# A two-block vision tower on one core: the last block divided by token halves, part of the low parts moved between engines, waits of the experts moved, the embedding split per block

**Trace summary.** The page is one execution under the profiler, slowest core; times in us unless marked ns, Lnnn a source line. Parts: engine busy times, 40 slices in busy tenths (PEclk is TensorE's granted clock), DMA queues, the critical chain, the costliest instruction groups (busy, mean ns, idle before and its releaser), DMA issues.

```text
span 354.4 us, 7795 instructions
## 1 busy us (share of the span) xinstructions
PE 329.8 (93%) x3322; PEld 308.6 (87%) x3322; DVE 218.0 (62%) x372; ACT 197.8 (56%) x327; POOL 144.7 (41%) x99
## 2 busy tenths in 40 slices
PE   6969999999999999999999989999999998895994
PEld 6947877889998999999999979999999998884794
DVE  2684214555564687676739584849394987548385
ACT  4662232756645684565776564646565563543681
POOL 3060001385442332736655537465564874000031
PEclk9998999999999999999999999999999999999699
DMA  8933560003000521586746475655656320000001
GB/s 288 395 124 108 148 241 0 2 6 122 4 2 4 178 75 51 195 282 198 221 141 229 148 217 170 194 193 181 202 171 252 104 75 20 3 3 2 1 0 68
DMA packets 30499, 44.42 MB, mean 125 GB/s; under 512 B 1587, under 2 KB 19315, under 8 KB 30333
## 3 DMA queue, kind: packets, MB, share of 16 engines
q1 hardware_dynamic: 27868, 39.89, 34.4%
q0 software_dynamic: 960, 2.43, 2.1%
q10 hardware_dynamic: 1632, 1.57, 1.4%
HBM read 38.22 MB, written 5.49 MB: 123 GB/s over the span
## 4 chain that ended last, share of the span: by engine, by line
PE 71%; DVE 13%; ACT 8%; issue 3%; DMA 2%; SPq 1%; ACTq 0%; POOL 0%; DVEq 0%
PE ps L1451 19%; PE ps L1453 18%; PE ps L1452 18%; PE ps L1483 3%; DVE c_region L907 3%; DMA w_stage<-in_w_v 2%; PE ps L1582 2%; PE ps L1609 2%; DVE w_lo L907 2%; PE ps L1476 2%; PE ps L1567 1%; DVE s_region L1246 1%; ACT w_hi L633 1%; ACT c_region L768 1%; DVE v_region L1195 1%
## 5 line engine op out<-in xcount | busy, mean ns | idle before, releaser
L1451 PE MATMUL ps<-c_region,w_hi 128*128 128x256 f32 (+2 forms) x320 | 95.1, 297 | 2.7 <-DVE c_region L907 1.5
L1453 PE MATMUL ps<-c_region,w_lo 128*128 128x256 f32 (+2 forms) x320 | 91.9, 287 | 0.0
L1452 PE MATMUL ps<-c_region,w_hi 128*128 128x256 f32 (+2 forms) x320 | 91.9, 287 | 0.0
L404 POOL TENSOR_TENSOR w_lo<-w_stage,w_hi 128x1024 fp32r<-128x1024 f32 x16 | 47.0, 2937 | 45.1 <-ACT w_hi L633 45.0
L1451 PEld LDWEIGHTS ps<-c_region,w_hi 128*128 128x128 f32 x320 | 61.0, 191 | 4.3 <-DVE c_region L907 2.5
L907 DVE TENSOR_TENSOR c_region<-s_region,c_region 128x512 fp32r<-128x512 f32 (+1 forms) x44 | 50.3, 1142 | 19.0 <-ACT c_region L768 13.3
L1452 PEld LDWEIGHTS ps<-c_region,w_hi 128*128 128x128 f32 x320 | 61.0, 191 | 0.2
L1453 PEld LDWEIGHTS ps<-c_region,w_lo 128*128 128x128 f32 x320 | 61.0, 190 | 0.0
L633 ACT ACTIVATE w_hi<-w_stage 128x1024 fp32r<-128x1024 f32 (+1 forms) x42 | 49.6, 1193 | 4.3 <-DVE v_region L1297 4.3
L1451 PE MATMUL ps<-xn_hi,w_hi 128*128 128x296 f32 x152 | 47.5, 313 | 0.0
L1453 PE MATMUL ps<-xn_hi,w_lo 128*128 128x296 f32 x152 | 45.5, 299 | 0.0
(11 more groups left out here) (183 smaller groups left out, 639.6 us busy)
## 6 DMA issues: line engine op xcount, KB each, us to landing
w_stage<-in_w_gate SPq DMA_DIRECT2D x17, 512.0 KB, 3.7
w_stage<-in_w_up SPq DMA_DIRECT2D x17, 512.0 KB, 4.6
w_stage<-in_w_down SPq DMA_DIRECT2D x8, 1024.0 KB, 5.5
expert_rows<-zeros SPq DMA_DIRECT2D x1, 1792.0 KB, 13.8
v_region<-in_patches SPq DMA_DIRECT2D x3, 576.0 KB, 5.9
v_region<-expert_rows SPq DMA_DIRECT2D x1, 1536.0 KB, 6.9
expert_out<-v_region ACTq DMA_DIRECT2D x6, 256.0 KB, 4.9
v_region<-in_w_l SPq DMA_DIRECT2D x1, 1280.0 KB, 7.8
```

What stands on the lines that cost most here:

```text
L404: g.tensor_tensor(piece(wl, n), piece(ws, n), piece(wh, n).bitcast(F32), ALU.subtract).then_inc(lo_e[n], 1)
L1451: mm(o, a_h, b_h, start=start, stop=False)
L1452: mm(o, a_h, b_l, start=False, stop=False)
L1453: return mm(o, a_l, b_h, start=False, stop=stop)
```

**Old kernel.**

| what | before |
|---|---|
| median of 3 runs | 357.97 us (357.24 to 359.82) |
| the profiled execution: its own time, its span | 356.51 us, 354.4 us |
| busy: PE, VectorE, ScalarE, GpSimd | 329.8, 218.0, 197.8, 144.7 us |
| chain that ended last | PE 71%, VectorE 13%, ScalarE 8%, issue 3%, DMA 2% |
| mean granted TensorE clock | 0.985 |

**Task.**

```python
def reference(x, ...):                      # x: 16 images, 3 x 96 x 96
    h = tokens(x)                           # 36 patches @ W_lin + b, class token, positions: 16 x 37 x 256
    h = h + attention(layernorm(h))         # 16 heads of 64, relative bias, softmax
    h = h + experts(layernorm(h))           # 7 routed experts (top 2) and a shared one, SwiGLU, hidden 1024
    h = h + scan(layernorm(h))              # d = sigmoid(x @ Wd + bd); s = (1 - d) * s + d * (x @ Wv + bv), over 37 tokens
    y = layernorm(h); p = y shifted by one token
    r = sigmoid((mu_r * y + (1 - mu_r) * p) @ W_r)             # receptance
    k = square(relu((mu_k * y + (1 - mu_k) * p) @ W_k))
    return h + r * (k @ W_v)
```

**Patch.** The parts of the diff are: the embedding's high and low parts per block of 128 features in place of three pairs of blocks; the value weights' low part divided between VectorE and GpSimd, and the low parts of the other two weights written behind the first norm on VectorE; in the experts, the waits for the next expert's first weights written ahead of the last `down`, and one wait left out; at the end of the experts two low parts from GpSimd to VectorE; the tail ordered by halves, with `1 - d` on ScalarE, table loads written elsewhere, the `keep_clock` matmuls (on zeros) distributed differently, and the output written per block. GpSimd makes the receptance's low parts before and after.

```diff
 GpSimd
-            for p in (1, 0):
+            for p in (2, 1, 0):
                 r = slice(p * W1 + W1 // 2, (p + 1) * W1)
-                pool.wait_ge(w_hi[p], 1)
+                pool.wait_ge(w_hi[p], 2 if p == 2 else 1)
+                if p == 0:
+                    pool.wait_ge(s["ln_lo"], 1)
                 g.tensor_tensor(wl[:, r], ws[:, r], wh[:, r].bitcast(F32), ALU.subtract).then_inc(s["up_lo"], 1)
...
-                for t in range(3):
+                for t in range(TT):
                     fetch(t)
-                half_low("u0", NX)
-                fetch(3)
-                down_low(NX, KH // 2)
-                fetch(4)
...
-            pool.wait_ge(s["gated"], 1)
-            g.tensor_tensor(chunk(tmp[5], 0), chunk(hT[:], 0), chunk(tmp[2], 0), ALU.add).then_inc(s["out0_ok"], 1)
 ScalarE
-                for o, x, n in ((wh, wlin_s, KF * D // 3), (patch_h, patch_s, PW // 3)):
-                    a.activation(o[:, i * n:(i + 1) * n], x[:, i * n:(i + 1) * n], ACT.Copy).then_inc(s["tok_hi"], 1)
+                for k in (2 * i, 2 * i + 1):
+                    for o, x, n in ((wh, wlin_s, D), (patch_h, patch_s, B * NP)):
+                        a.activation(o[:, k * n:(k + 1) * n], x[:, k * n:(k + 1) * n], ACT.Copy).then_inc(s["tok_hi"], 1)
             act.wait_ge(d_w[2], 16)
-            w_high(2, W1)
+            for k in range(KD):
+                r = slice(2 * W1 + k * INNER, 2 * W1 + (k + 1) * INNER)
+                a.activation(wh[:, r], ws[:, r], ACT.Copy).then_inc(w_hi[2], 1)
...
+            square(2, 0)
+            root(2, 0)
+            high(2, 0)
+            square(2, 1)
+            root(2, 1)
+            sigmoid_tables()
+            high(2, 1)
...
+            def deltas(c):
...
+                for m in range(KD):
+                    r = slice(m * N + c * NC, m * N + (c + 1) * NC)
+                    act.wait_ge(s["ra_sig"], 4 * c + m + 1)
+                    a.activation(tmp[2][:, r], tmp[0][:, r], ACT.Copy, scale=-1.0, bias=1.0).then_inc(s["ra_sig"], 1)
...
-            square(3, 0)
-            square(3, 1)
-            root(3, 0)
-            root(3, 1)
-            act.wait_ge(s["l1_lo"], 5)
-            previous(0)
-            preload(ACT.Sigmoid, 6)
-            mix_high(0)
-            previous(1)
-            mix_high(1)
...
+            deltas(0)
+            deltas(1)
+            log_exp_tables()
+            square(3, 0)
+            root(3, 0)
+            act.wait_ge(s["l1_lo"], 5)
+            previous(0, 1)
+            square(3, 1)
+            mix_high(0, 1, 2)
+            root(3, 1)
+            previous(0, 0)
+            previous(1, 1)
+            mix_high(0, 0, 4)
+            mix_high(1, 1, 6)
+            previous(1, 0)
+            sigmoid_tables()
+            mix_high(1, 0, 8)
+            relu_high(0)
+            receptance(0)
+            relu_high(1)
+            receptance(1)
 VectorE
-            dve.wait_ge(w_hi[2], 1)
-            w_low(2, W1)
...
-            dve.wait_ge(w_hi[1], 1)
-            w_low(1, W1 // 2)
+            dve.wait_ge(w_hi[2], 1)
+            w_low(2, INNER)
 
             for i, (m, c) in enumerate(MC):
                 dve.wait_ge(s["tok_mm"], i + 1)
...
             norm(0)
+            for p in (1, 0):
+                dve.wait_ge(w_hi[p], 1)
+                w_low(p, W1 // 2)
...
+                    if final:
+                        piece_low("u0", NX)
                     low(3)
...
                         weigh(2)
+                        dve.wait_ge(hi_e["dn"], NX + 1)
+                        sub(piece(wl, "dn", KH // 2), piece(ws, "dn", KH // 2),
+                            piece(wh, "dn", KH // 2)).then_inc(lo_e["dn"], 1)
...
-                normal(2, 0)
                 dve.wait_ge(s["b_dn"], BACK)
                 dve.wait_ge(s["merged"], 2)
                 add_merged(0, 1)
                 add_merged(1, 1)
+                normal(2, 0)
...
+            link(inject(0))
+            v.memset(pat(xnf[:], 0, [T + 1, KD * B]), 0.0)
+            link(states(0))
+            add_states(0)
+            link(inject(1))
+            centre(3, 0)
+            link(states(1))
+            add_states(1)
+            normal_spread(0)
+            centre(3, 1)
+            mix(0, 1, 0)
+            mix_low(0, 1)
+            normal_spread(1)
+            mix(0, 0, 2)
+            mix(1, 1, 4)
+            mix_low(1, 3)
+            mix(1, 0, 6)
+            relu_square(0)
+            relu_low(0)
+            relu_square(1)
+            relu_low(1)
 TensorE
             for k in range(KF):
-                pe.wait_ge(s["tok_lo"], 2 * (k // 2) + 2)
+                pe.wait_ge(s["tok_lo"], 2 * k + 2)
...
+            keep_clock(8)
             pe.wait_ge(s["cls_set"], 1)
             norm(0)
...
-                    half_ready(0, e)
-                    pe.wait_ge(s["g_xh"], e)
-                    pe.wait_ge(s["g_xl"], e)
+                    if e == 1:
+                        half_ready(0, 1)
+                        pe.wait_ge(s["g_xl"], 1)
                     gate_up(0)
...
                     for i in range(3):
                         down(i)
+                    half_ready(0, e + 1)
                     down(3).then_inc(s["g_y"], 1)
...
-            norm(3)
-            keep_clock(26)
...
+            mean(3, 0)
+            keep_clock(4, 1)
+            variance(3, 0)
+            keep_clock(3, 1)
+            mean(3, 1)
+            keep_clock(6, 1)
+            variance(3, 1)
+            keep_clock(3, 1)
...
+            project(0, 3, xk_h, xk_l)
+            keep_clock(8)
+            project(0, 2, xh, xl)
+            project(1, 3, xk_h, xk_l)
+            project(1, 2, xh, xl)
```

More of the change, by code:

```diff
@@ L233, in vit_tower @@
             "weighted cbe_set hid_hi hid_lo dn_mm moe_mm l1_hi l1_lo ra_mm ra_sig "
-            "mix_mul mix_ok mix_hi mix_lo mixr_lo rk_mm r_sig k_relu k_sq k_hi k_lo vv_mm gated out_ok out0_ok").split()}
+            "mix_mul mix_ok mix_hi mix_lo mixr_lo rk_mm r_sig k_relu k_sq k_hi k_lo vv_mm out_ok").split()}
         d_patch = [sem(f"d_patch{i}") for i in range(3)]
@@ L321, in _ @@
             sp.wait_ge(w_lo[2], 1)
+            sp.wait_ge(s["up_lo"], 1)
             sp.dma_start(part(2).rearrange("p (k n) -> p k n", k=HP), rows(w_o, HP)).then_inc(d_w[2], 16)
@@ L350, in _ @@
             sp.wait_ge(w_lo[0], 1)
-            sp.wait_ge(s["up_lo"], 2)
+            sp.wait_ge(s["up_lo"], 3)
             load("g0", 0)
             sp.wait_ge(w_lo[1], 1)
-            sp.wait_ge(s["up_lo"], 1)
+            sp.wait_ge(s["up_lo"], 2)
             load("u0", 0)
@@ L380, in _ @@
             for c in range(C):
[L381 to L384, removed]
+                sp.wait_ge(s["out_ok"], KD * (c + 1))
                 sp.dma_start(out.rearrange("(m p) n -> p m n", p=P)[:, :, c * NC:(c + 1) * NC],
@@ L430, in _ @@
                     r = slice(2 * W1 + (t - 4) * W1 // 4, 2 * W1 + (t - 3) * W1 // 4)
-                    pool.wait_ge(w_hi[2], 2)
+                    pool.wait_ge(w_hi[2], 3)
                     w = g.tensor_tensor(wl[:, r], ws[:, r], wh[:, r].bitcast(F32), ALU.subtract)
@@ L515, in _ @@
             for c in range(C):
-                pool.wait_ge(s["mix_hi"], 2 * c + 2)
-                g.tensor_tensor(chunk(xl[:], c), chunk(tmp[2], c), chunk(xh[:], c).bitcast(F32),
+                pool.wait_ge(s["mix_hi"], (2, 4)[c])
+                g.tensor_tensor(chunk(xl[:, 0:KD * N], c), chunk(tmp[2], c), chunk(xh[:, 0:KD * N], c).bitcast(F32),
                                 ALU.subtract).then_inc(s["mixr_lo"], 1)
-            pool.wait_ge(s["gated"], 1)
-            g.tensor_tensor(chunk(tmp[5], 0), chunk(hT[:], 0), chunk(tmp[2], 0), ALU.add).then_inc(s["out0_ok"], 1)
         @block.scalar
@@ L843, in _, with sigmoid_tables @@
                 last_high(*range(5))
+            def sigmoid_tables():
+                a.preload_act_table_set("sigmoid_and_others")
             log_exp_tables()
[L845 to L853, removed]
@@ L855, in previous @@
-            def previous(c):
-                act.wait_ge(s["ln_xn"], 8 + 2 * c)
[L858 to L869, removed]
@@ L871, in _ @@
-            log_exp_tables()
-            square(3, 0)
-            square(3, 1)
-            root(3, 0)
-            root(3, 1)
-            act.wait_ge(s["l1_lo"], 5)
-            previous(0)
-            preload(ACT.Sigmoid, 6)
-            mix_high(0)
-            previous(1)
-            mix_high(1)
-            for c in range(C):
+            square(2, 0)
[5 more added lines that the diff above has]
+            high(2, 1)
@@ new lines, in deltas @@
+            def deltas(c):
+                for m in range(KD):
+                    i = KD * c + m
+                    act.wait_ge(s["ra_mm"], 2 * i + 1)
+                    a.activation(tmp[0][:, m * N + c * NC:m * N + (c + 1) * NC], bank(4 + i, NC), ACT.Sigmoid,
```

(110 more changed lines are left out.)

**Outcome.** The kernel now needs 1.6% less time.

The changed kernel took 351.9 us (median of 4 runs, 351.16 to 352.32) where the kernel before took 357.61: a ratio of 0.984, 95% interval 0.980 to 0.988. Timed again beside the kernel before, on another chip, it took 353.52 against 359.55 us: 0.981 (0.977 to 0.985). So it is 1.6 to 1.9% faster, some 6 us, where 9 were forecast. Ratios and mean clocks leave out executions over 1.5% slower than the fastest of the same kernel, which the medians include, so the two can differ a little.

A forecast was written before the change was run, and what follows sets the result against it. TensorE, busy 93% of the span, was taken as the bound, with gains at the two ends and expert seams: 3.0 + 1.7 + 5.0 - 0.7 = 9.0 us, giving 349 us from 357.97, between 345 and 354.

The forecast's parts named there:

- Seams between experts: Between experts: four waits removed or written earlier save half of TensorE's 3.5 us in six 0.6 us gaps, 1.7 us.
- Tail: After the experts: norm by halves 3.1 us, shifted products 0.9, sigmoid table load 1.0, together 5.0 us saved.
- half of the means and variances: Last norm: half 0 normalised under half 1's scan hides half of 2.34 + 3.89 us, 3.1 us.
- half of the shifted products: After the last norm: half of the shifted products' 1.83 us is hidden along with the norm, 0.9 us.
- The table load: After the experts: the sigmoid table's load of 1.28 us now runs beside `normal`, saving 1.0 us.
- Front: Embedding and first norm: VectorE's low parts moved or halved start the norm about 3.3 us earlier; 3.0 us counted.
- The charge of 0.7 us: End of the experts: two low parts of about 1.5 us each go to VectorE, mostly idle there; costs 0.7 us.
- The other side: After the experts: smaller matmul groups drop TensorE to half clock, losing 10 us, leaving 359 us; no separate chance given.
- the middle: Between the kernel's two ends: TensorE is busy 93% of the span, so little to gain; no term given.

**Why the prediction was right in direction and too large.**

The main cause of the 1.6 to 1.9% is two parts of the change in about equal shares: the tail by halves put alone into the kernel before gave 0.992 of its time (3.0 us), and the changed kernel with the old tail gave 0.992 too (2.8 us), nearly all by the front, since tail and experts' parts together, with the old front, gave no more than the tail alone (0.993). The parts multiply to 0.984, which is what was measured.

Some of this is the clock, and that part of the agreement is luck. The changed kernel's mean granted clock was 0.992 and 0.995 in its two timings, that of the kernel before 0.984 to 0.986. With 2.5 us for each 0.01, the slope over the runs of all kernels, an estimated 2 of the some 6 us go with the clock, and 4 are left at equal clock: by the same estimate 2.3 for the tail alone (clock 0.988) and 2.1 with the old tail (0.987). The sum of the prediction held no term for a higher clock; it had the clock only as a possible loss. What in the change raised it is not shown.

- **Seams between experts, forecast 1.7 us, worth nothing.** The step that failed: it took six issue gaps of 0.6 us for gaps at the waits that the change moves, those at an expert's start. The gaps belong to a group of 112 matmuls with the hidden values as weights, 16 for each of 7 experts: they stand ahead of the first `down`, behind waits that the change does not touch. After the change the row is still 3.5 us in six gaps. The profile's group row had the shape that tells where; the row of waits by line, a helper's line, had not.
- **Tail, forecast 5.0 us, 3.0 by the times.** The mechanism held: half 0 is normalised while half 1's scan runs, which was to hide half of the means and variances, 3.1 us, and half of the shifted products; with the last norm taken undivided again the kernel loses 0.7 to 0.9%, 2.3 to 3.4 us. The size was too large because the 2.34 and 3.89 us of means and variances before were durations at half clock. At full clock the kernel with the undivided norm went from scan to second variance in 4.2 us, against 6.3. In the traces the tail is 4.6 us shorter (37.0 against 41.7), of which 1.6 is the division by that comparison and 2.1 the clock of that one execution. The table load, forecast at 1.0 us for running beside `normal`, is still on the chain with its 1.28 us: from the mean ahead of the scan to the scan's last addition it took 15.74 us after and 16.36 before, 0.6 less for all that changed there. The change has put a loss into the tail as well: the norm ahead of the scan now leaves TensorE idle before its second variance, and where the clock fell there, as in the trace of the kernel with the query weights' copy moved behind the first norm, the stretch from the mean ahead of the scan to the last matmul took 36.0 in place of 34.2 us.
- **Front, forecast 3.0 us, about 2.8 by the times, but not as argued.** The first norm was to start 3.3 us earlier, with VectorE's low parts out of the way, and all behind it to keep that. The tokens were added up 3.4 us earlier (16.0 against 19.4), but the means of the norm started only 1.9 us earlier (18.6 against 20.5): a row of eight matmuls on zeros, new in the change, stands ahead of them on TensorE, and without it they started at 17.2. What was missed is ScalarE's list: the copy of the query weights stands ahead of the norm's squares and waits for its transfer until 20.2 us, so the squares came only 0.7 us earlier than before (22.0 against 22.7). In that execution the half clock then took this away: the variances lasted 3.95 us against 2.26, and the value matmuls began at 29.4 us against 28.4. With the copy written behind the norm the squares came 1.4 us earlier still, and the ratio went to 0.977 (0.972 to 0.981). How the times gain 2.8 us when the chain of one trace shows less stays open in part: the value matmuls began at 29.4, 27.9 and 26.8 us in three executions of the same code up to there, and at 28.4 and 29.7 in two with the front as before, a spread as large as the effect.
- **The charge of 0.7 us for the low parts given to VectorE** did not show: with the experts' parts in, beside the tail, the ratio was 0.993, without them 0.992, with about 0.004 to either side.
- **The other side, half clock in the tail with 10 us lost,** came in part only: about 1.7 us in the stretch ahead of the scan, in some executions. Over the runs the clock was higher after the change than before. Whether the rows of zeros have a part in it is not shown: without one or the other the mean was 0.987, but with all of them and the last norm undivided it was 0.988. That they are worth time is not shown either: 0.990 and 0.986 of the time before without them.
- **Not in the sum: the middle.** The prediction left the middle out, as little was to be had there. In the changed kernel's trace it is longer: from the first value matmul to the first matmul of the routed experts 131.5 us (29.4 to 160.9) against 129.3 before (28.4 to 157.6), each with 3.4 us at half clock, and 1.5 us of it are waits of TensorE behind a stop of ScalarE. With the tail put alone into the kernel before, whose code there is unchanged, these waits came to 3.0 us. There is one trace of the kernel before, so whether it is usually free of them stays open.

**What to carry to other kernels.**

Before an idle gap is put into a sum, find the instruction behind it by the shape and the count of its group, not by its line, when a helper issues every matmul. When one engine's list is cleared ahead of a step, read the lists of the other engines on that step's chain for what stands next: here one copy that waited for a transfer took most of what was freed. Durations of matmuls in a stretch at half clock are not prices, and one execution of each kernel does not tell effects of 2 us apart; undoing one part at a time, timed beside the kernel before, does. Where the granted clock moves the time as much as the change does, compare kernels at equal clock as well.

**What the runs showed of the hardware.**

The granted clock differs from one execution to the next: single runs of the kernel before had means from 0.973 to 0.993, those of the changed kernel from 0.985 to 1.0, and over the runs a time was about 2.5 us longer for each 0.01 less (one slope fitted to all kernels together, each with a level of its own). The half-clock stretches sit at different places each time, and a wait just ahead of them is not always to be seen: in the changed kernel's trace the clock fell at 23.0 us, where TensorE had waited 2.0 us until 22.7, and again at 29.8, behind 7 us without a wait.

A table load cost ScalarE 1.28 us and nothing more: the sigmoid's began at 316.85 as the root ended and the next activation began at 318.14. The Trainium skill, "ScalarE: Activation LUTs", section "What ACT_TABLE_LOAD costs", gives a drain of 1.38 us on top; this trace shows none, and the measurement decides.

In the shared expert ScalarE stood still once although TensorE had by its rows made the input some 2 us before (start us, us, then the idle time before):

```profile
150.81 0.42 ACT L652 ACTIVATE s_region<-ps 128x296 f32<-128x296 f32 x1 [2.37 <-remote]
```

TensorE then waited for what hangs on it (us in total, times, longest us, 140 to 160 us):

```profile
PE ps L1724 <- DVE s_region L1157: 0.8, 1, 0.8
PE ps L1484 <- DVE c_region L929: 0.7, 1, 0.7
```

The traces of all other kernels with a part of the change show such a stop at this place, of 1.6 to 3.8 us, with 1.1 to 3.0 us of waits of TensorE behind it; that of the kernel before shows neither. What causes the stops was not tried.
